# First expert product of a mixture-of-experts stage: operands swapped, its weights fetched per tile

### Which function is being tuned?

```python
def _L0_ffn_ref(x, router_w, router_b, expert_up, expert_down):
    ...
    x_flat = x.reshape(-1, D)
    logits = x_flat @ router_w + router_b
    probs = jax.nn.softmax(logits, axis=-1)
    top_w, top_idx = jax.lax.top_k(probs, TOP_K)
    comb = jnp.sum(top_w[..., None] * jax.nn.one_hot(top_idx, E, dtype=x.dtype), axis=1)
    output = jnp.zeros_like(x_flat)
    for e in range(E):
        h = jax.nn.gelu(x_flat @ expert_up[e].T, approximate=False)
        out_e = h @ expert_down[e].T
        output = output + comb[:, e:e + 1] * out_e
    return output.reshape(B, S, D)
...
x = x + _L0_ffn_ref(_layernorm(x, axis=-1), L0_ffn_router_w, L0_ffn_router_b, L0_ffn_expert_up, L0_ffn_expert_down)
```

### Which lines change?

The first weights become the stationary operand, in 128 x 128 blocks, and the transposed rows the moving one, 128 columns: 16 small matmuls for a tile in the place of 4 of 512 columns. Their result is in the layout that the second product reads, so the transposes between the products and their copies out of PSUM go, and the GELU writes that layout. The first weights are no longer kept in SBUF: SyncE's queue fetches the expert's 1 MB for each tile, ahead of the tile's rows, into one of three buffers, once the first product of the tile three back has ended. A third column of the table gives the place of the weights.

```diff
-    HF = F // 2
+    HB = FB // 2
     W = D + 2
     REGION = T + P
     DUMP = E * REGION
     SLOT_TILES = (2 * T - E) // P + E
     EW = KD * F
     ZB = 6
+    UB = 3
...
-        up = m.sb("up", [P, E * EW]); down = m.sb("down", [P, E * FB * D])
+        up = m.sb("up", [P, UB, KD, F]); down = m.sb("down", [P, E * FB * D])
...
-        zs = m.sb("zs", [P, ZB, W]); zsT = m.sb("zsT", [P, 2, KD, P]); h = m.sb("h", [P, 2, F]); hT = m.sb("hT", [P, 2, FB, P]); y = m.sb("y", [P, 2, D])
+        past = m.sb("past", [P, E]); eidx = m.sb("eidx", [P, 2]); gone = m.sb("gone", [P, E]); first = m.sb("first", [P, 2]); table = m.sb("table", [P, 3])
+        padpos = m.sb("padpos", [P, E]); padidx = m.sb("padidx", [P, E], U32); where = m.sb("where", [1, 3, P], U32)
+        zs = m.sb("zs", [P, ZB, W]); zsT = m.sb("zsT", [P, 2, KD, P]); hT = m.sb("hT", [P, 2, FB, P]); y = m.sb("y", [P, 2, D])
...
-        ps_h = [m.psum(f"ps_h{i}") for i in range(2)]
+        ps_h = m.psum("ps_h")
...
+        up_rows = w["upT"].rearrange("e (k p) f -> p (e k) f", p=P)
...
             for n in range(SLOT_TILES):
                 if n >= ZB:
                     sp.wait_ge(added[(n - ZB) % 2], 16 * ((n - ZB) // 2 + 1))
+                if n >= UB:
+                    sp.wait_ge(up_psum, 2 * (n - UB) + 2)
+                which = sp.value_load(where[0:1, 2, n:n + 1], min_val=0, max_val=(E - 1) * KD)
+                sp.dma_start(up[:, n % UB], up_rows[:, bass.ds(which, KD), :]).then_inc(up_loaded[n % UB], 16)
                 row = sp.value_load(where[0:1, 1, n:n + 1], min_val=0, max_val=DUMP)
                 sp.dma_start(zs[:, n % ZB, :], slots[bass.ds(row, P), :]).then_inc(zs_loaded[n % ZB], 16)
...
+            nc.vector.tensor_scalar(table[:, 2:3], eidx[:, 0:1], float(E - 1), float(KD), ALU.min, ALU.mult)
...
-            def copy_hT(n):
-                for j in range(2):
-                    dve.wait_ge(hT_psum, 2 * n + j + 1)
-                    if n >= 2:
-                        dve.wait_ge(down_psum, n - 1)
-                    nc.vector.tensor_copy(hT[:, n % 2, j * (FB // 2):(j + 1) * (FB // 2), :], ps_h[j][:].rearrange("p (f t) -> p f t", t=P)).then_inc(hT_ready, 1)
+            nc.vector.tensor_copy(where[0:1, :, :], ps_h[0:1, 0:3 * P].rearrange("p (c t) -> p c t", c=3)).then_inc(where_ready, 1)
 
...
                 dve.wait_ge(zs_loaded[n % ZB], 16 * (n // ZB + 1))
-                copy_hT(n)
                 weigh(n)
...
             for e in range(E):
-                act.dma_start(up[:, e * EW:(e + 1) * EW].rearrange("p (k f) -> p k f", k=KD), w["upT"][e].rearrange("(k p) f -> p k f", p=P)).then_inc(w_loaded, 16)
                 act.dma_start(down[:, e * EW:(e + 1) * EW].rearrange("p (k f) -> p k f", k=FB), w["downT"][e].rearrange("(k p) f -> p k f", p=P)).then_inc(w_loaded, 16)
...
-                    act.wait_ge(hT_psum, 2 * (n - 2) + j + 1)
-                nc.scalar.activation(h[:, n % 2, j * HF:(j + 1) * HF], ps_up[j][:], ACT.Gelu).then_inc(h_ready, 1)
+                    act.wait_ge(down_psum, n - 1)
+                nc.scalar.activation(hT[:, n % 2, j * HB:(j + 1) * HB, :], ps_up[j][:].rearrange("p (f t) -> p f t", t=P), ACT.Gelu).then_inc(h_ready, 1)
...
-            pe.wait_ge(w_loaded, 2 * E * 16)
+            pe.wait_ge(w_loaded, E * 16)
...
             def up_half(n, j):
                 pe.wait_ge(sT_ready, n + 1)
+                pe.wait_ge(up_loaded[n % UB], 16 * (n // UB + 1))
                 if n >= 1:
                     pe.wait_ge(h_ready, 2 * (n - 1) + j + 1)
-                for k in range(KD):
-                    ins = nc.tensor.matmul(ps_up[j][:], zsT[:, n % 2, k, :], up[:, bass.ds(expert[n] + (k * F + j * HF), HF)], start=(k == 0), stop=(k == KD - 1))
+                for f in range(HB):
+                    for k in range(KD):
+                        ins = nc.tensor.matmul(ps_up[j][:, f * P:(f + 1) * P], up[:, n % UB, k, (j * HB + f) * P:(j * HB + f + 1) * P], zsT[:, n % 2, k, :],
+                                               start=(k == 0), stop=(k == KD - 1))
                 ins.then_inc(up_psum, 1)
-
-            def transpose_h(n):
-                for j in range(2):
-                    pe.wait_ge(h_ready, 2 * n + j + 1)
-                    if n >= 1:
-                        pe.wait_ge(hT_ready, 2 * (n - 1) + j + 1)
-                    for f in range(FB // 2):
-                        ins = nc.tensor.transpose(ps_h[j][:, f * P:(f + 1) * P], h[:, n % 2, (j * (FB // 2) + f) * P:(j * (FB // 2) + f + 1) * P], ident[:])
-                    ins.then_inc(hT_psum, 1)
 
             def down_rows(n):
                 if n >= 2:
                     pe.wait_ge(y_ready, n - 1)
                 for j in range(2):
-                    pe.wait_ge(hT_ready, 2 * n + j + 1)
-                    for f in range(j * (FB // 2), (j + 1) * (FB // 2)):
+                    pe.wait_ge(h_ready, 2 * n + j + 1)
+                    for f in range(j * HB, (j + 1) * HB):
                         ins = nc.tensor.matmul(ps_dn[n % 2][:, 0:D], hT[:, n % 2, f, :], down[:, bass.ds(expert[n] + f * D, D)], start=(f == 0), stop=(f == FB - 1))
                 ins.then_inc(down_psum, 1)
 
@@ -787,8 +779,6 @@
                     load_experts(n + 2)
                 if n + 1 < SLOT_TILES:
                     up_half(n + 1, 0)
-                transpose_h(n)
-                if n + 1 < SLOT_TILES:
                     up_half(n + 1, 1)
                 if n + 2 < SLOT_TILES:
                     transpose_rows(n + 2)
```

More of the change, by code:

```diff
@@ L422, in mixture_of_experts @@
         cnt = m.sb("cnt", [P, E]); more = m.sb("more", [P, E, T // P]); tiles = m.sb("tiles", [P, E]); upto = m.sb("upto", [P, 4, E])
-        past = m.sb("past", [P, E]); eidx = m.sb("eidx", [P, 2]); gone = m.sb("gone", [P, E]); first = m.sb("first", [P, 2]); table = m.sb("table", [P, 2])
-        padpos = m.sb("padpos", [P, E]); padidx = m.sb("padidx", [P, E], U32); where = m.sb("where", [1, 2, P], U32)
-        zs = m.sb("zs", [P, ZB, W]); zsT = m.sb("zsT", [P, 2, KD, P]); h = m.sb("h", [P, 2, F]); hT = m.sb("hT", [P, 2, FB, P]); y = m.sb("y", [P, 2, D])
+        past = m.sb("past", [P, E]); eidx = m.sb("eidx", [P, 2]); gone = m.sb("gone", [P, E]); first = m.sb("first", [P, 2]); table = m.sb("table", [P, 3])
+        padpos = m.sb("padpos", [P, E]); padidx = m.sb("padidx", [P, E], U32); where = m.sb("where", [1, 3, P], U32)
+        zs = m.sb("zs", [P, ZB, W]); zsT = m.sb("zsT", [P, 2, KD, P]); hT = m.sb("hT", [P, 2, FB, P]); y = m.sb("y", [P, 2, D])
         ps_t = m.psum("ps_t"); ps_l = m.psum("ps_l")
         ps_up = [m.psum(f"ps_up{i}") for i in range(2)]
-        ps_h = [m.psum(f"ps_h{i}") for i in range(2)]
+        ps_h = m.psum("ps_h")
         ps_dn = [m.psum(f"ps_dn{i}") for i in range(2)]
@@ L436, in mixture_of_experts @@
         count_psum = m.sem("count_psum"); pad_ready = m.sem("pad_ready"); table_ready = m.sem("table_ready"); table_psum = m.sem("table_psum"); where_ready = m.sem("where_ready")
-        zs_loaded = [m.sem(f"zs_loaded{b}") for b in range(ZB)]; sT_psum = m.sem("sT_psum"); sT_ready = m.sem("sT_ready"); up_psum = m.sem("up_psum"); h_ready = m.sem("h_ready")
-        hT_psum = m.sem("hT_psum"); hT_ready = m.sem("hT_ready"); down_psum = m.sem("down_psum"); y_ready = m.sem("y_ready"); added = [m.sem(f"added{b}") for b in range(2)]
+        up_loaded = [m.sem(f"up_loaded{b}") for b in range(UB)]; zs_loaded = [m.sem(f"zs_loaded{b}") for b in range(ZB)]; sT_psum = m.sem("sT_psum"); sT_ready = m.sem("sT_ready"); up_psum = m.sem("up_psum"); h_ready = m.sem("h_ready")
+        down_psum = m.sem("down_psum"); y_ready = m.sem("y_ready"); added = [m.sem(f"added{b}") for b in range(2)]
         LOADS = 5
+        up_rows = w["upT"].rearrange("e (k p) f -> p (e k) f", p=P)
         block = stack.enter_context(nc.Block())
@@ L629, in _ @@
             dve.wait_ge(table_psum, 1)
-            nc.vector.tensor_copy(where[0:1, :, :], ps_h[0][0:1, 0:2 * P].rearrange("p (c t) -> p c t", c=2)).then_inc(where_ready, 1)
-            def copy_hT(n):
-                for j in range(2):
-                    dve.wait_ge(hT_psum, 2 * n + j + 1)
-                    if n >= 2:
-                        dve.wait_ge(down_psum, n - 1)
-                    nc.vector.tensor_copy(hT[:, n % 2, j * (FB // 2):(j + 1) * (FB // 2), :], ps_h[j][:].rearrange("p (f t) -> p f t", t=P)).then_inc(hT_ready, 1)
+            nc.vector.tensor_copy(where[0:1, :, :], ps_h[0:1, 0:3 * P].rearrange("p (c t) -> p c t", c=3)).then_inc(where_ready, 1)
             def weigh(n):
@@ L733, in _ @@
             pe.wait_ge(table_ready, 1)
-            for i in range(2):
-                ins = nc.tensor.matmul(ps_h[0][0:1, i * P:(i + 1) * P], table[:, i:i + 1], ident[:], start=True, stop=True)
+            for i in range(3):
+                ins = nc.tensor.matmul(ps_h[0:1, i * P:(i + 1) * P], table[:, i:i + 1], ident[:], start=True, stop=True)
             ins.then_inc(table_psum, 1)
```

(2 more changed lines are left out.)

### What does the profiler show before the change?

The page is one execution under the profiler, slowest core; times in us unless marked ns, Lnnn a source line. Parts: engine busy times, 40 slices in busy tenths (PEclk is TensorE's granted clock), DMA queues, the critical chain, the costliest instruction groups (busy, mean ns, idle before and its releaser), DMA issues. The chain is left out here.

```text
span 4273.2 us, 139676 instructions
## 1 busy us (share of the span) xinstructions
PE 3434.2 (80%) x61716; PEld 2480.6 (58%) x61716; DVE 2725.9 (64%) x5921; ACT 1433.6 (34%) x3221; POOL 919.8 (22%) x1018
## 2 busy tenths in 40 slices
PE   7833999995788888888888888888888888746777
PEld 4623667663566556666666566656666665524545
DVE  6834222222776777677767776777777677747887
ACT  1101111111344444444443444444444444321111
POOL 2216111211212222322232223222321232100000
PEclk9955999997799999989998999999988989877988
DMA  2163122222000000000000000000000000010000
GB/s 63 43 244 104 30 34 34 33 34 85 8 6 10 7 7 6 10 7 6 7 10 7 7 6 10 7 7 6 11 7 7 6 11 6 4 28 22 22 20 14
DMA packets 84279, 106.24 MB, mean 25 GB/s; under 512 B 14121, under 2 KB 74153, under 8 KB 83617
## 3 DMA queue, kind: packets, MB, share of 16 engines
q1 hardware_dynamic: 53280, 53.29, 4.2%
q0 software_dynamic: 19824, 23.03, 3.7%
q10 hardware_dynamic: 10576, 20.97, 1.4%
HBM read 59.29 MB, written 40.05 MB: 23 GB/s over the span
## 5 line engine op out<-in xcount | busy, mean ns | idle before, releaser
L970 POOL TENSOR_TENSOR da_M<-da_M,da_decay 128x512 f32<-128x512 f32 x256 | 276.0, 1108 | 723.0 <-DVE da_prev_end L1085 406.0
L1275 ACT COPY da_Ub<-da_U 32x256 f32<-32x256 f32 x1024 | 412.1, 402 | 17.1
L1110 DVE TENSOR_TENSOR da_eGn<-da_eGn,da_z 128x30 f32<-128x30 f32 (+14 forms) x960 | 352.7, 367 | 32.9
L1109 DVE TENSOR_TENSOR da_z<-da_eGn 128x30 f32<-128x30 f32 (+14 forms) x960 | 348.8, 363 | 27.6
L1556 PE MATMUL da_C<-da_Ub,da_Km 128*64 128x256 f32 x2048 | 306.5, 419 | 12.7 <-DVE da_M L1133 5.2
L759 PE MATMUL moe_ps_up<-moe_up,moe_zsT 128*128 x568 | 269.4, 597 | 1.4 <-ACT moe_zsT L678 1.4
L1388 PE MATMUL da_unit<-da_wx,da_xnT 128*128 128x512 f32 x512 | 255.5, 624 | 16.2 <-ACT da_xnT L1221 14.8
L777 PE MATMUL moe_ps_dn<-moe_down,moe_hT 128*128 x1136 | 257.0, 379 | 0.9 <-DVE moe_hT L637 0.9
L1454 PE MATMUL da_unit<-da_cum,da_sp 128*128 128x132 f32 x1024 | 195.5, 358 | 76.5 <-DVE da_ssm L1064 71.3
L1395 PE MATMUL da_unit<-da_xnT,da_wx 128*128 128x128 f32 x2048 | 243.8, 278 | 9.4 <-ACT da_eGn L1260 9.0
L1395 PEld LDWEIGHTS da_unit<-da_xnT,da_wx 128*128 128x128 f32 x2048 | 235.1, 193 | 17.8 <-ACT da_eGn L1260 17.8
(11 more groups left out here) (289 smaller groups left out, 7254.9 us busy)
## 6 DMA issues: line engine op xcount, KB each, us to landing
moe_zs<-moe_slots SPq DMA_DIRECT2D x71, 129.0 KB, 2.1
moe_up<-in_upT ACTq DMA_DIRECT2D x8, 1024.0 KB, 13.8
moe_down<-in_downT ACTq DMA_DIRECT2D x8, 1024.0 KB, 12.8
la_x<-in_x SPq DMA_DIRECT2D x16, 256.0 KB, 3.6
stream<-la_y SPq DMA_DIRECT2D x32, 128.0 KB, 2.3
moe_x<-stream SPq DMA_DIRECT2D x8, 512.0 KB
da_x<-moe_acc SPq DMA_DIRECT2D x128, 32.0 KB, 2.0
stream<-da_xz SPq DMA_DIRECT2D x128, 32.0 KB, 1.6
```

The costliest lines, as they stand in the source:

```text
L970: ins = nc.gpsimd.tensor_tensor(st_, st_, decay[:, par, rec, 2 * g:2 * g + 2].rearrange("p a b -> p (a b)").unsqueeze(2).to_broadcast([P, ...
L1109: c.link(tt(t, Xm[:, s + 1:C, s:s + 1].to_broadcast([P, below, s]), Xm[:, s:s + 1, 0:s].to_broadcast([P, below, s]), ALU.mult))
L1110: c.link(tt(Xm[:, s + 1:C, 0:s], Xm[:, s + 1:C, 0:s], t, ALU.add))
L1275: ins = nc.scalar.copy(Ub[rows_of(b), :, :, b, :], U[rows_of(b), rec])
```

### How long did it take before?

| what | value |
|---|---|
| time, median of 3 runs | 4256.25 us (4253.89 to 4263.85) |
| the profiled execution's own time | 4274.97 us |
| its span in the profile | 4273.2 us |
| TensorE busy | 3434.2 us (80%) |
| VectorE busy | 2725.9 us (64%) |
| ScalarE busy | 1433.6 us (34%) |
| GpSimd busy | 919.8 us (22%) |
| granted TensorE clock, mean | 0.893 of full speed |

### What was predicted before the run?

The prediction took TensorE to bound the kernel in the expert tiles. It summed 57 us from the tiles and 25 at the start, less 5 for the first weights, to 77 us less: 4180 us, range 4158 to 4222 us.

### Faster or slower?

The edit saved 1.6% of the run time.

| | before | changed |
|---|---|---|
| time, median | 4260.05 us | 4190.77 us |
| lowest to highest, 4 runs each | 4253.89 to 4268.74 us | 4188.08 to 4197.53 us |
| ratio, 95% interval | | 0.9841 [0.9822, 0.986] |
| the profiled execution's span | 4273.2 us | 4195.7 us |
| TensorE busy / its weight loads | 3434.2 / 2480.6 us | 3367.9 / 2563.7 us |

The account below looks back on a forecast made before the run.

Parts of the forecast that it names:

- That TensorE sets the tile's time: In the expert tiles: TensorE bounds the kernel, its matmuls following without a gap, 7.98 us from tile to tile.
- Its copies: VectorE's copies in the expert tiles: they were hidden, so removing them is worth nothing.
- What a tile saves: Expert tiles: the 0.87 us of transposes go, the first product gains nearly nothing; 0.8 us x 71 = 57 us less.
- the price of the first product: Swapped first product in a tile: 32 narrow instructions at 0.109 us take 3.5 us, against 3.44 us for the wide ones.
- The gain at the start: Before the tiles: half of TensorE's wait for the routing's copy gained, some 25 us, less about 5 us for first weights.
- ScalarE's stand at its own loads: Layer start: ScalarE stands 54.9 us issuing 16 weight loads before its first routing copy; TensorE waits 37.8 us for it.
- That the fetch would keep up: Tiles: a megabyte per 7.1 us, issued 14 us ahead, should land well before use; landed in 13.8 us where several queued.
- the way to a slower kernel: Tiles: weights or stores slow each other to about 9 us a tile; 51 us more, 4307 us; slower by over 0.2%: 0.10.
- The sum: Whole kernel: 57 us from tiles plus 25 at the start less 5 for the first weights, 77 us less.
- the wait for the first weights: First tile: it now waits for its fetched weights, about 5 us more.

### Why was the prediction right, and two of its terms too large?

**The main cause.** Of the 68.0 us that the layer became shorter, 53.4 us came in the 71 tiles: TensorE, which does not pause there, no longer transposes the eight blocks between the two products, and that took 0.87 us of each tile. A tile went from 7.98 to 7.25 us. With the operands swapped and all weights kept in SBUF, taken from there in a fixed order, it took the same 7.25 us, and the kernel 4201.1 us against 4257.52 us. The other 14.6 us came ahead of the first tile, where ScalarE had eight 1 MB loads less to issue before its first copy of the routing.

**That TensorE sets the tile's time** was right. It was busy for 400 of 400 us between 500 and 900 us, before and after, at the full 2.4 GHz. VectorE went from 89.03 to 26.61 us of work in that stretch. Its copies were forecast to be worth nothing, and nothing is left for them: the transposes' 0.87 us less the 0.13 us by which the first product grew are 0.74 us, and a tile became 0.73 us shorter.

**What a tile saves** was put at 0.8 us and measured 7.98 - 7.25 = 0.73 us; over the layer 57 us were forecast and 53.4 us came. The step that missed was the price of the first product. The prediction took the pace of the transposes, 0.109 us for each load with 128 columns, as 3.5 us for 32, and then called the difference to the 3.44 us of the wide matmuls nearly nothing. The 32 took 3.57 us, or 3.57 / 32 = 0.112 us each: 0.13 us more than the wide ones, 9 us over 71 tiles. It is not the traffic of the fetch: with no fetch the 32 took 3.57 us as well. The same columns in four times as many instructions, each with a weight load of its own, cost a small toll; whether the instruction or its load costs it, no run tells apart. By the Trainium skill, TensorE: Matmul & The Clock Gate, section "Back-to-back issue gap", an isolated matmul of 128 columns takes 134 cycles at 2.4 GHz and one of 512 takes 518, so the narrow form would pay an estimated 4 x 134 - 518 = 18 cycles for the same columns. The trace agrees if each instruction here, half of a float32 matmul, takes twice that, a factor taken from the match and not tested: 2 x 134 / 2.4 = 112 ns for the 112 ns measured, and 2 x 518 / 2.4 = 432 ns for the 1.72 / 4 = 0.43 us measured. For a sustained stream of loads and matmuls the same section of the Trainium skill has about 81 and 131 ns, by which the narrow form would take some 2.5 times as long; here it took 3.57 us in the place of 3.44, and the measurement decides.

**The gain at the start** was put at 25 - 5 = 20 us and measured 14.6 us. That ScalarE's stand at its own loads was the cause was right: with eight of the loads moved to a later time, and nothing else changed, the first product started 18.8 us sooner and the kernel took 4234.44 us against 4258.43 us. The step that missed was its size: the prediction halved a wait of 54.9 us as if all of it were the issue of loads, and 14.2 us of it had passed before the first load was issued. ScalarE's last work ended at 238.9 us in the trace before, its first load began at 253.12 us:

```profile
238.35 0.58 ACT L303 COPY la_oT<-la_ps_oT 128x512 f32<-128x512 f32 x1 [8.47 <-PE la_ps_oT L363]
253.12 0.43 ACTq L655 DMA_DIRECT2D moe_up<-in_upT  x1
...
290.40 3.42 ACTq L657 DMA_DIRECT2D moe_acc<-stream  x1
293.86 0.58 ACT L662 COPY moe_zT<-moe_ps_t 128x512 f32<-128x512 f32 x1 [54.93 <-issue]
```

The 16 loads held it for 290.40 - 253.12 = 37.3 us. In the changed kernel the 8 took 19.1 us, and the store behind them 0.6 us less:

```profile
254.53 19.07 ACTq L654 DMA_DIRECT2D moe_down<-in_downT  x8
273.63 2.87 ACTq L655 DMA_DIRECT2D moe_acc<-stream  x1
276.54 0.59 ACT L660 COPY moe_zT<-moe_ps_t 128x512 f32<-128x512 f32 x1 [36.52 <-issue]
```

So 18.8 us were gained at the first copy, not 25. They reached the end of GpSimd's scatters nearly whole: from the first to the last of them it took 105.2 us before and 106.0 us after, and the last one, of padding, started 17.9 us sooner after ScalarE's first load. Then the first rows came later, since the first megabyte of weights stands ahead of them in SyncE's queue (SPq; the last line is TensorE's first work in the tiles, which waited for the rows):

```profile
397.30 0.96 POOL L507 DMA_INDIRECT moe_slots<-moe_pad,moe_padidx  x1 [0.30 <-issue]
401.48 0.41 SPq L471 DMA_DIRECT2D moe_up<-in_upT  x1
402.67 0.36 SPq L473 DMA_DIRECT2D moe_zs<-moe_slots  x1
...
406.89 0.69 PE L749 MATMUL moe_ps_t<-moe_ident,moe_zs 128*128 128x128 f32 x2 [23.50 <-DMA moe_zs<-moe_slots]
```

The rows' load was issued 1.2 us behind the weights', and TensorE started 406.89 - 402.67 = 4.2 us after it, where it was 419.98 - 418.54 = 1.4 us in the kernel before. From the last scatter to the first product it was 421.2 - 413.8 = 7.4 us before and 408.0 - 397.3 = 10.7 us after. With the fetch alone added it was 402.0 - 391.4 = 10.6 us, with the operands alone swapped 419.2 - 412.1 = 7.1 us. So the fetch ahead of the rows costs 10.7 - 7.4 = 3.3 us, which were forecast as 5.

**That the fetch would keep up** was right. It was the condition of the whole forecast; the prediction named as the way to a slower kernel that weights and stores slow each other down until a tile takes 9 us. With the fetch alone added to the kernel before, a tile still took 7.98 us while 165 GB/s moved in the place of 34, and that kernel gained, to 4233.75 us against 4258.43 us. The accumulating stores landed in 3.7 us in the changed kernel, 3.8 us before. How long a fetch of weights takes to land, the profile does not show.

**The sum.** Forecast 77 us less, measured 69 us less (ratio 0.9841 [0.9822, 0.986]). Of the 9 us by which the layer's 68.0 fall short, 4 lie in the tiles and 5 at the start; both terms were too large, so nothing cancelled but the 2 us by which the wait for the first weights was put too high. The forecast of 4180 us was counted from 4256.25 us for the kernel before, whose median is now 4260.05 us; that is 4 us more of the way to 4190.77.

### What carries over to other kernels?

When a transpose stands between two products only because the first one's result has the wrong layout, swap the first one's operands, so that its result comes out as the next one's stationary operand: price the narrow matmuls by the start-to-start pace of narrow ones in the trace, and where TensorE sets the tile's time the gain is the transposes less that toll. Here TensorE was never idle and the DMA engines were at 0.22 of their time, and a fetch of the weights for each tile, issued two tiles ahead, cost nothing. The fetch is not needed for the gain at the start: eight loads issued late gave 18.8 us there, the fetch alone 16.4 us. It is what lets the swapped product use weights that are chosen at run time. A wait "for issue" in front of an engine's first instruction is to be split by that engine's own DMA issues in the timeline before it is priced, and big loads that are needed late are best issued by a queue whose engine has nothing to compute, and late.

### What did the runs show of the hardware?

An engine that issues DMAs can stand at them for long. The first load took ScalarE 0.43 us, the later ones up to 4.8 us each (here the shortest, median and longest of the first weights' 8 loads, in ns, then the first and last start), while the DMA engines were fully busy at 358 GB/s (253 to 294 us of the kernel before, in the second view):

```profile
L655 ACTq DMA_DIRECT2D moe_up<-in_upT x8: 431/4188/4780, 253.1 to 284.9; - x8
```

```profile
253.00:294.00 41.00, 2.21 (x8) 1.48 (x8) 3.90 (x20) 0.14 (x1) 2.33 (x2) 0.50 1.02 358
```

To give half of the loads to another queue at the same moment did not help: ScalarE's first copy came 43.0 us after its first load in the place of 40.8 us, and the kernel took 4258.55 us against 4258.43 us. The Trainium skill, DMA: Bandwidth & Descriptors, section "Issuing engines are not separate DMA queues", says that DMAs run on the same 16 engines whichever engine started them; the run with two queues agrees. The same section of the Trainium skill also says that the time to initiate a DMA is usually small beside the DMA itself. Here it was not small: the eight more loads cost ScalarE 37.3 - 19.1 = 18.2 us, 2.3 us each, where 1 MB at the measured 358 GB/s is an estimated 2.9 us, and the measurement decides.

The weight loads of TensorE were busy for 377.11 of 400 us with the swapped operands, against 278.54 us before, and still hid behind the matmuls: at most the 0.13 us of the narrow form were added to a tile.

A float32 stationary operand could not take its address from a register, while the moving operand of the kernel before did. So weights that are kept in SBUF and chosen at run time can't be the stationary operand where they lie; a fetch into a buffer at a fixed address, as in the changed kernel, goes around that.
